# Attention plus a two-layer graph network on eight cores: a residual in two pieces, its normalisation on ScalarE, a new order in the first slot, and five unread matmuls

**Profile.** The page is one execution under the profiler, slowest core; times in us unless marked ns, Lnnn a source line. Parts: engine busy times, 40 slices in busy tenths (PEclk is TensorE's granted clock), DMA queues, the critical chain, the costliest instruction groups (busy, mean ns, idle before and its releaser), DMA issues.

```text
span 322.1 us, 5756 instructions; the slowest of 8 cores (317.2 to 322.1 us)
## 1 busy us (share of the span) xinstructions
PE 305.5 (95%) x1973; PEld 258.5 (80%) x1973; DVE 232.2 (72%) x575; ACT 196.8 (61%) x426; POOL 112.2 (35%) x121
## 2 busy tenths in 40 slices
PE   7899999999999978999999989999999999999990
PEld 5679877877787755787788968999889998899990
DVE  1499677887978796776746994456965569659886
ACT  3388988787978988788941363246540265234565
POOL 5179439950000740008140710930007100165045
PEclk9599999999999989999999999999999999999998
DMA  4922683695431249100008400020000000000014
GB/s 120 277 76 61 178 229 92 142 318 123 101 91 48 62 91 311 47 3 1 3 0 234 150 2 0 0 75 0 2 2 0 2 0 0 2 0 1 2 49 147
DMA packets 17916, 24.49 MB, mean 76 GB/s; under 512 B 3296, under 2 KB 11104, under 8 KB 17888
## 3 DMA queue, kind: packets, MB, share of 16 engines
q1 hardware_dynamic: 17312, 24.03, 26.9%
q10 hardware_dynamic: 576, 0.10, 0.2%
HBM read 14.95 MB, written 1.57 MB: 51 GB/s over the span
## 4 chain that ended last, share of the span: by engine, by line
PE 81%; DVE 8%; issue 3%; DMA 3%; ACT 2%; POOL 2%; SPq 0%; POOLq 0%; DVEq 0%; ACTq 0%
PE bank L652 14%; PE bank L500 12%; PE bank L721 10%; PE bank L703 9%; PE bank L468 9%; PE bank L677 7%; PE bank L516 7%; PE bank L493 6%; PE bank L475 3%; DMA x_raw<-in_xT 2%; DVE sm L1105 1%; PE bank L696 1%; PE bank L628 1%; DVE stats L1140 1%; PE bank L731 1%
## 5 line engine op out<-in xcount | busy, mean ns | idle before, releaser
L840 ACT ACTIVATE sm<-sm,least 128x512 f32<-128x512 f32 x96 | 69.5, 725 | 10.0 <-DVE least L1105 9.1
L1105 DVE CUSTOM_DVE_ANT_0 sm<-bank,bias 128x512 f32<-128x512 f32 x96 | 64.7, 682 | 11.4 <-PE bank L493 10.6
L500 PE MATMUL bank<-ident,sm 128*128 128x128 f32 x384 | 59.1, 277 | 2.5 <-DVE pT L1114 0.9
L500 PEld LDWEIGHTS bank<-ident,sm 128*128 128x128 f32 x384 | 46.6, 142 | 17.7 <-issue 5.6
L493 PE MATMUL bank<-k_stack,q_stack 96*128 96x512 f32 x96 | 41.9, 436 | 0.0
L468 PE MATMUL bank<-xs,weights 128*128 128x512 f32 x108 | 34.1, 435 | 2.2 <-ACT xs L813 2.2
L1114 DVE COPY pT<-bank 128x512 f32<-128x512 f32 x41 | 28.1, 686 | 10.9 <-PE bank L500 10.9
L848 ACT COPY pT<-bank 128x512 f32<-128x512 f32 x48 | 27.7, 578 | 10.6 <-PE bank L500 10.4
L1543 POOL TENSOR_TENSOR weights<-x_raw,weights 128x1152 fp32r<-128x1152 f32 x3 | 8.0, 2679 | 61.7 <-ACT weights L866 61.7
L652 PE MATMUL bank<-xs,weights 128*128 128x512 f32 x108 | 29.4, 406 | 0.1
L652 PE MATMUL bank<-hT,weights 128*128 128x512 f32 x108 | 25.7, 394 | 0.9 <-DVE m_left L1181 0.6
(11 more groups left out here) (179 smaller groups left out, 613.2 us busy)
## 6 DMA issues: line engine op xcount, KB each, us to landing
q_stack<-q_hi_part SPq DMA_DIRECT2D x40, 64.0 KB, 2.0
k_stack<-k_hi_part SPq DMA_DIRECT2D x40, 64.0 KB, 2.3
aT<-in_adjT SPq DMA_DIRECT2D x2, 1024.0 KB, 7.6
x_raw<-in_xT SPq DMA_DIRECT2D x6, 256.0 KB, 4.4
y<-in_x SPq DMA_DIRECT2D x2, 768.0 KB, 8.1
q_stack<-q_lo_part SPq DMA_DIRECT2D x20, 64.0 KB, 2.1
bias<-in_adj SPq DMA_DIRECT2D x1, 1024.0 KB, 6.6
k_stack<-k_lo_part SPq DMA_DIRECT2D x16, 64.0 KB, 2.0
```

Source lines behind the costliest of these rows:

```text
L500: last = nc.tensor.transpose(ps_t[T % 2][:, m * P:(m + 1) * P], sm[:, T % RING, m * P:(m + 1) * P], ident[:, :])
L840: nc.scalar.activation(tile, tile, ACT.Exp, bias=least[:, T % RING:T % RING + 1], scale=-1.0, accum_out=sums[G % 2][:, n, j:j + 1]).then_i ...
L1105: nc.vector.tensor_tensor_reduce(out=sm[:, T % RING, :], in0=ps_s[T % 3][:, :], in1=bias[u][:, t // HG, :], scale=1.0, scalar=BIG, op0=ALU ...
```

**Timings so far.**

| | us |
|---|---|
| median of 3 runs | 322.41 |
| lowest of them | 320.96 |
| the profiled execution | 323.8 |
| span of its slowest core (core 4) | 322.1 |
| spans of its eight cores | 317.2 to 322.1 |

**Task.**

```python
# attention over 12 heads of 32, masked by adj
scores = q @ k.T / sqrt(32) + beta * adj          # adj > 0 only
x = layernorm(x + softmax(scores) @ v)            # "y" in the kernel
# two layers of the second network, h = x at first
m_left, m_right = h @ W_left[l].T, h @ W_right[l].T
u = upper triangle of h @ m_left.T, lower of h @ m_right.T, / sqrt(384)
e = exp(u) * adj
h = relu(layer_norm((e / e.sum(2)) @ (h @ W_lin[l].T + b_lin[l]), a, b))
out = layernorm(x + h)
```

**Modification.**

- Second graph: the residual is added in two pieces, the first 256 features before the last group is normalised; GpSimd works out `-mean * rstd`, and ScalarE normalises with scale and bias in place of VectorE.
- First slot: lists of ScalarE and VectorE are written out in a new order; GpSimd's `diagonals(1)` waits for the slot's last row.
- First graph: GpSimd adds its residual ahead of a weight's low part instead of behind it; a projection of k and its parts stand one tile earlier; one copy of an even tile goes from ScalarE to VectorE (68) and one the other way (88).
- Five matmuls whose result nothing reads follow the tiles T = 63 to 67; ahead of the first projection there are 5 and 3 of them instead of 3 and 2.

```diff
-    PE_Q[5], PE_K[5] = (48, 49, 50), (59, 60, 61)
-    HI_Q[5], LO_Q[5], HI_K[5], LO_K[5] = 54, 55, 62, 62
+    PE_Q[5], PE_K[5] = (48, 49, 50), (58, 59, 60)
+    HI_Q[5], LO_Q[5], HI_K[5], LO_K[5] = 54, 54, 61, 61
...
-            (47, 48, 49), (53, 54, 55))
-    DVE_V = (at(1, 5), at(2, 5), 51, 57)
+            (47, 48, 49), (53, 54, 56))
+    DVE_V = (at(1, 5), at(2, 5), 51, 56)
...
-    ACT_EVEN = (60, 64, 66, 68, 76, 82, 86)
+    ACT_EVEN = (60, 64, 66, 76, 82, 86, 88)
+    BLANKS = (63, 64, 65, 66, 67)
...
                     if h and w is w_q:
-                        keep_busy(4 - h)
+                        keep_busy((5, 3)[h - 1])
...
+        def keep_warm(T):
+
+            if T == BLANKS[0]:
+                pe.wait_ge(k_lo, GROUPS)
+            nc.tensor.matmul(ps_w[1][:, :], xs[:, 0, 0, 0:P], xs[:, 0, 0, :], start=True, stop=True)
...
             if c == 0 and layer(k) == 0:
-                pe.wait_ge(x1_ready, k + 1)
+                pe.wait_ge((x1_ready, x1_by_act)[k], (1, NT)[k])
...
             share(T)
+            if T in BLANKS:
+                keep_warm(T)
...
+        def layernorm0(n):          # ScalarE
+
+            act.wait_ge(shift_ready, 1)
+            nc.scalar.activation(y[1][:, n, :], y[1][:, n, :], ACT.Identity, bias=shift0[:, n:n + 1],
+                                 scale=rstd[:, n:n + 1]).then_inc(x1_by_act, 1)
...
             if k == 0:              # ScalarE, slot 0
                 exp_row(0, 0)
+                layernorm0(0)
                 value_hi(0, 3)
+                layernorm0(1)
+                layernorm0(2)
+                layernorm0(3)
+                feature_hi(1, 0)
+                exp_row(0, 1)
+                row_hi(0, 0)
+                feature_hi(1, 1)
+                feature_hi(1, 2)
+                row_hi(0, 1)
+                exp_row(0, 2)
+                side_hi(1, DC)
+                row_hi(0, 2)
+                exp_row(0, 3)
+                side_hi(1, DC + 1)
+                row_hi(0, 3)
...
+        def attention_residual(columns):
+
+            return nc.vector.tensor_tensor(y[1][:, :, columns], att[:, :, columns], y[1][:, :, columns], ALU.add)
...
         invert(GROUPS - 1)          # VectorE
+        dve.wait_ge(normed, GROUPS - 1)
+        dve.wait_ge(xn_loaded, NB * 16)
+        attention_residual(slice(0, (DC - 1) * P))
         value_lo(0, 2)
         normalise(GROUPS - 1)
         dve.wait_ge(normed, GROUPS)
-        dve.wait_ge(xn_loaded, NB * 16)
-        nc.vector.tensor_tensor(y[1][:, :, :], att[:, :, :], y[1][:, :, :], ALU.add).then_inc(y_ready, 1)
+        attention_residual(slice((DC - 1) * P, D)).then_inc(y_ready, 1)
...
                 mask_row(0, 0)      # VectorE, slot 0
-                layernorm0(1)
                 value_lo(0, 3)
                 mask_row(0, 1)
+                weigh_row(0, 0)
+                mask_row(0, 2)
+                feature_lo(1, 0)
+                weigh_row(0, 1)
+                feature_lo(1, 1)
+                feature_lo(1, 2)
+                row_lo(0, 0)
+                weigh_row(0, 2)
+                mask_row(0, 3)
+                side_lo(1, DC)
+                row_lo(0, 1)
+                weigh_row(0, 3)
+                row_lo(0, 2)
+                side_lo(1, DC + 1)
+                row_lo(0, 3)
...
+            if u:                   # GpSimd
+                nc.gpsimd.tensor_scalar(mean_neg0[:, :], mv[:, :, 0], -1.0, None, ALU.mult)
             pool.wait_ge(var_done, u + 1)
             nc.gpsimd.tensor_tensor(rstd[:, :], var_e[:, :], half_neg[:, :], ALU.pow).then_inc(rstd_done, 1)
+            if u:
+                pool.wait_ge(rstd_done, u + 1)
+                nc.gpsimd.tensor_tensor(shift0[:, :], mean_neg0[:, :], rstd[:, :], ALU.mult).then_inc(shift_ready, 1)
...
         build_bias(1, range(NT))
-        layer_weight_lo(0)
 
         pool.wait_ge(normed, DC)
         pool.wait_ge(xn_loaded, NB * 16)
         nc.gpsimd.tensor_tensor(y[0][:, :, :], att[:, :, :], y[0][:, :, :], ALU.add).then_inc(y_ready, 1)
+        layer_weight_lo(0)
         layer_weight_lo(1)
...
             if k == 0:
+                pool.wait_ge(e_lo, NT)
                 diagonals(1)
```

More of the change, by code:

```diff
@@ L124, in build @@
     shift2 = [sb(f"shift2_{u}", [P, NT]) for u in range(NB)]
+    shift0, mean_neg0 = sb("shift0", [P, NT]), sb("mean_neg0", [P, NT])
     c_square = sb("c_square", [P, NT])
@@ L233, in build @@
     pick_ready, b_hi, b_lo = sem("pick_ready"), sem("b_hi"), sem("b_lo")
+    x1_by_act, shift_ready = sem("x1_by_act"), sem("shift_ready")
     c_squared = sem("c_squared")
@@ L784, in _ @@
         scores(0, 2)
-        for c in range(DC):
-            features(1, c)
+        features(1, 0)
+        features(1, 1)
+        features(1, 2)
         scores(0, 3)
@@ L1011, in _ @@
                 exp_row(k, 0)
[L1012 to L1023, removed]
+                feature_hi(k + 1, 0)
+                exp_row(k, 1)
+                row_hi(k, 0)
+                feature_hi(k + 1, 1)
+                feature_hi(k + 1, 2)
+                row_hi(k, 1)
+                exp_row(k, 2)
+                row_hi(k, 2)
+                side_hi(k + 1, DC)
+                exp_row(k, 3)
+                side_hi(k + 1, DC + 1)
+                row_hi(k, 3)
             for r in range(DC + 2, 3 * DC):
@@ L1146, in mean_var0, with layernorm0 @@
             last.then_inc(mv_done, 1)
-        def layernorm0(u):
-            dve.wait_ge(rstd_done, u + 1)
+        def layernorm0():
+            dve.wait_ge(rstd_done, 1)
             for n in range(NT):
-                last = nc.vector.tensor_scalar(y[u][:, n, :], y[u][:, n, :], mv[:, n, 0:1], rstd[:, n:n + 1],
+                last = nc.vector.tensor_scalar(y[0][:, n, :], y[0][:, n, :], mv[:, n, 0:1], rstd[:, n:n + 1],
                                                ALU.subtract, ALU.mult)
@@ L1326, in residual_and_shift @@
         def residual_and_shift(u, n):
-            dve.wait_ge(x1_ready, u + 1)
+            dve.wait_ge(x1_by_act, NT)
             nc.vector.tensor_tensor(y_lb[:, n, :], y[u][:, n, :], lb_row[:, :], ALU.add).then_inc(y_lb_ready, 1)
@@ L1405, in _ @@
             if T == DVE_NORM0:
-                layernorm0(0)
+                layernorm0()
             if T in PE_FEATURES0:
@@ L1444, in _ @@
                 mask_row(k, 1)
[L1445 to L1459, removed]
+                weigh_row(k, 0)
+                feature_lo(k + 1, 0)
+                weigh_row(k, 1)
+                feature_lo(k + 1, 1)
+                mask_row(k, 2)
+                feature_lo(k + 1, 2)
+                row_lo(k, 0)
+                weigh_row(k, 2)
+                mask_row(k, 3)
+                row_lo(k, 1)
+                side_lo(k + 1, DC)
+                weigh_row(k, 3)
+                row_lo(k, 2)
+                side_lo(k + 1, DC + 1)
+                row_lo(k, 3)
             for r in range(DC + 2, 3 * DC):
```

**Predicted.** TensorE, busy for 95% of the span, was taken to bound the kernel where the change acts. Terms: 0.8 + 0.5 + 0.9 = 2.2 us off 322.4, so 320.2 us, range 318.6 to 322.5.

**Effect.** Run time went down by 0.91%.

| | before | after |
|---|---|---|
| median of 19 runs each, us | 321.42 | 318.59 |
| ratio of the times, 95% interval | | 0.9909 (0.9889 to 0.9929) |
| the profiled execution, us | 323.8 | 318.07 |
| spans of its eight cores, us | 317.2 to 322.1 | 314.7 to 316.3 |

The change takes 2.83 us off, 0.9%. Two of the 19 executions of the kernel before (338.4 and 357.68 us) fell into a slower state, and the ratios and the counts of cores over all executions leave such ones out (without them the median before is 321.22 us). The page of the kernel after, slowest core: its span, busy time of the engines, and granted clock in 40 slices (in tenths, 9 for 0.9 or more).

What follows compares the result with a forecast made beforehand.

Steps and rivals of the forecast that it cites:

- The step that named the cause of the gain: Second graph, first slot: TensorE waits for VectorE; taking the 2.23 us normalisation off VectorE helps win back 0.8 us.
- The second graph's term of 0.8 us: Normalisation off VectorE, residual mostly early, diagonals kept away: 0.8 us back of 0.9 us TensorE idle between 186 and 192 us.
- The first graph's 0.5 us: First graph: copy 68 leaving ScalarE brings 0.4 us, the earlier residual and projection 0.1 us.
- 0.4 us to the waits for the features' low half: First graph: with copy 68 off ScalarE, the later of TensorE's 1.3 us of waits shrink, the first stays: 0.4 us.
- 0.1 us to the rest: First graph: residual forward on GpSimd and projection one tile earlier give little, VectorE and ScalarE being full 114 to 118 us.
- The 0.9 us for the blank matmuls among the tiles: Five blanks fit TensorE's idle time from 114 to 118 us and may keep the clock: 0.9 us of 1.7 us lost.
- The feared way to slower: Blanks fail to hold the clock and delay due work, 5 x 0.48 us, while fuller ScalarE delays rows and features: about 324.5 us.

**Why the prediction missed: a near total made of wrong terms.**

The forecast was 2.2 us less, 320.2 us, range 318.6 to 322.5. The kernel went from 321.42 to 318.59 us, 2.83 us less, just below the lower end. The forecast counted down from 322.4 us, the median of three executions; 19 executions of the same kernel have 321.42. That is 1.0 us of the 1.6 us between 320.2 and 318.59, and the gain is 0.6 us larger than forecast. The direction holds, and that the total comes so near is in part luck: of its terms one was half of what it should be (0.8 for 1.7 us), one too small (0.5 for 0.8 us), one is worth nothing that was measured (0.9 us), and one was missing.

**The main cause is VectorE's lateness in the first slot.** TensorE waited there for low halves that VectorE makes: by the listed waits 0.2 us for that of a feature and 0.6 us for that of a side. The change takes 1.7 us out on every core, from the last transpose of the attention to the first context, 33.4 to 31.7 us. With the second graph's part alone (split residual, normalisation on ScalarE, new lists of the first slot, the diagonals' wait) the same 31.7 us came, and 320.36 us where before took 321.7.

**For the whole of it two things are needed together: a head start of VectorE (it comes earlier to the slot's rows), and an order that puts what TensorE waits for ahead of the slot's rows.** With the new lists alone the stretch stayed at 33.3 us and the time at 322.19 us (before: 322.36), because a wait of 1.4 us ahead of the sides took the place of those inside them. With all but the lists it was 32.6 us, half of the gain. With the lists and the split residual it was 32.3 us, with the lists and the diagonals' wait 32.4 us. With the lists, the split and one more head start, either ScalarE's normalisation or the diagonals' wait, it was 31.7 us, as with all. The lists with ScalarE's normalisation and no split were not tried.

**The step that named the cause of the gain failed: that it comes from taking the 2.23 us normalisation off VectorE.** With the normalisation back on VectorE and all else kept, the kernel took 318.79 us and the stretch 31.7 us. Two things make it free there. VectorE idles for 2.00 us in that place when ScalarE normalises, as its next operation needs a value from ScalarE. And with the diagonals moved the four operations take 1.65 us, not 2.22. The move is one of two interchangeable head starts: with the diagonals early, the stretch was 32.3 us with the normalisation on VectorE and 31.7 us with it on ScalarE, 0.6 us apart. The Trainium skill's page "Perfetto Trace Analysis", section "Optimizing Scalar/DVE Operations", says that offloading work to ScalarE may make sense if VectorE is saturated. The trace agrees only in part: VectorE was busy for 9.53 of the 10 us from 174 to 184 us before (core 3), and the move pays 0.6 us as long as the diagonals stand beside it, but nothing once they are moved.

**The second graph's term of 0.8 us was half of what was measured, 1.7 us.** The wait it named, for VectorE's low halves, was the right one. Its size was taken from TensorE's idle time, 0.9 us in windows from 186 to 192 us. Windows of core 3 from the start of the corners to the first context, before and after, show what that leaves out:

```profile
180.67:195.33 14.66, 13.79 (x61) 10.73 (x60) 10.72 (x22) 6.42 (x12) 1.10 (x2) 1.00 0.01 1
180.19:193.17 12.98, 12.98 (x62) 10.73 (x60) 8.82 (x17) 5.43 (x10) 5.09 (x12) 1.00 0.01 1
```

TensorE is shown idle for 0.87 us before (14.66 - 13.79), and the stretch takes 1.68 us more (14.66 - 12.98). Start times divide it: the 54 matmuls of the sides took 13.67 us to the contexts, against 12.40 without waits, 1.27 us lost; and the corners' start to the sides' was 0.99 instead of 0.58 us, 0.41 lost where the profile lists a wait of 0.16. The ends of matmuls in the profile are modelled, so some 0.25 us of that wait was drawn as busy. The Trainium skill's page "Perfetto Trace Analysis", section "Tensor Engine Instruction (MATMUL, LD_WEIGHTS)", says the same: the profiler estimates these ends and does not observe them. This trace agrees, with 0.16 us listed for 0.41 us lost.

**The first graph's 0.5 us was 0.8 us, and most of it came from another wait.** T = 63 to 76 went from 17.1 to 16.3 us on cores with the full clock. The forecast gave 0.4 us to the waits for the features' low half, by the copy of tile 68, and 0.1 us to the rest. TensorE's waits from 108 to 130 us on a core with the full clock (core 3), before:

```profile
PE bank L500 <- ACT pT L856: 0.9, 1, 0.9
PE bank L628 <- DVE xs L1175: 0.9, 2, 0.7
PE bank L500 <- DVE pT L1114: 0.4, 1, 0.4
...
PE bank L500 <- ACT pT L848: 0.3, 1, 0.3
```

and with the new places but without the blanks (core 5):

```profile
PE bank L637 <- DVE xs L1213: 0.7, 1, 0.7
...
PE bank L503 <- DVE pT L1148: 0.3, 1, 0.3
PE bank L503 <- ACT pT L860: 0.3, 1, 0.3
PE bank L503 <- ACT pT L868: 0.3, 1, 0.3
```

The waits for the features' low half (xs) fell from 0.9 to 0.7 us. The waits for copies of transposed tiles (pT) fell from 1.6 to 0.9 us, and a wait for y of 0.4 us stayed. That the new places did it and not the blanks is shown: without the blanks the stretch is 16.3 us too, and with the old places and no blanks 17.1 us. Which of the places (projection, residual, copies) did most was not tried.

**The 0.9 us for the blank matmuls among the tiles was not found.** Without them the kernel took 318.05 us (ratio 0.989, with them 0.9909), and no core's clock fell in its trace. The forecast read a dip on the slowest core and gave half of its loss to every run. In the three traces with the first graph's places as before, the clock fell at 114 to 118 us on 5 of 24 cores, and cost about 1.4 us where it did (T = 63 to 76 in 18.5 instead of 17.1 us). In the eight traces with the new places it fell on none of 64, eight of them without blanks. Eight cores are few, so that the blanks guard against rare dips is not excluded.

**Not counted at all were the added blanks at the start.** On the slowest core of the profile before, the clock was 0.5 for 6.8 us from 9 us on, and its attention began at 20.6 us where most cores began near 17. In four traces with 3 and 2 blanks 8 of 32 cores showed such a fall within 20 us; in seven traces with 5 and 3 blanks it was 3 of 56. Over all executions, with the old number put back alone 9 of 80 cores had a mean clock of 0.988 or less, in 7 of 10 executions; in the seven kernels with 5 and 3 blanks it was 10 of 504, in 9 of 63 executions (the bound was picked after the runs). With the old number put back alone the kernel took 319.24 us, the slowest core 317.5 instead of 316.9 us and the median core the same 315.4. That is about 0.6 us on the slowest core. It lies within the intervals of the times (0.9907 against 0.9909), so it rests on the counts of cores.

The terms as measured: 1.7 + 0.8, 2.4 us before rounding (1.66 + 0.76), on every core, which carries the median core from 317.6-318.0 to 315.4 us, and on the slowest core some tenths from the start. The feared way to slower, 324.5 us with blanks in the way (five of 0.48 us on 322.4 would by themselves make 324.8), did not show: the stretch with the blanks takes the same 16.3 us as without.

**What to carry to other kernels.**

When an engine off the main chain runs late, ask for a head start and an order together, and check each alone: here the order without the head start only moved the wait, and the head start without the order brought half. Take out each part of a change while the others stand, and also with its neighbour out: one of two interchangeable parts looks worthless while the other is in. Judge by the distance between start times across the whole stretch, not by one piece of it or by the idle time shown. When the metric is the slowest of several cores, read all cores, since a dip that one core shows need not be the one that the next run pays for.

**What the runs showed of the hardware that was not expected.**

- VectorE's operations stretch while GpSimd works beside them. Four normalising operations took 2.22 us beside the diagonals before and 1.65 us without. In two kernels that differ only in the diagonals' wait they took 2.23 and 1.65 us. A predicated copy took 0.61 instead of 0.31 us, a product of two tiles 0.89 instead of 0.69. GpSimd's own took 0.99 instead of 0.46 us at times. From the timeline of core 3 before:

```profile
178.40 0.61 DVE L1210 COPY_PREDICATED e_row<-pick_low,e_diag 128x128 f32<-128x128 uint32 x1
...
178.92 0.99 POOL L1556 TENSOR_TENSOR up<-up,diag_t 128x128 f32<-128x128 f32 x1
...
180.12 0.89 DVE L1215 TENSOR_TENSOR e_row<-e_row,aT 128x512 f32<-128x512 f32 x1
```

  The Trainium skill's page "SBUF — State Buffer", section "Who interferes with whom", gives a shared pair of ports of the two engines as the only such place, and an exclusive lock. The trace agrees that both engines' operations are lengthened when they overlap (0.61 and 0.99 us above); whether by an exclusive lock no run here shows.
- With the diagonals early and the normalisation on ScalarE, the kernel still took 318.86 us and the stretch from last transpose to first context 31.7 us. With the normalisation on VectorE the early diagonals cost 0.6 us in it (32.3 instead of 31.7). Such a lengthening costs only while VectorE has no slack.
- The clock fell to 0.5 (1.2 GHz, the lower of its two levels) for 3.4 or 6.8 us at the start on some cores and not on others with the same program, after TensorE had been idle for some microseconds of the loads (1.73 us busy of 4 on core 4 of the old start).
